# Ten chunks of two blocks and three of four in the stream of a graph layer, in place of six and five

### Which function is being tuned?

```python
# x: 4096 x 256, adj: 4096 x 4096 (sparse, float32), 8 experts of 256 x 256
xn  = layernorm(x)
m   = (adj > 0)
inc = adj + m / max(sqrt(rowsum(m * m)), 1e-12)
x   = x + (inc @ xn) / rowsum(inc)
y   = layernorm(x)
w   = softmax(y @ W_gate + b_gate) - 0.25 * sigmoid(y @ W_thr + b_thr)
w   = w * (w >= 0);  w = w / rowsum(w)          # 1 where the sum is 0
x   = x + sum over e of w[:, e] * (y @ W_exp[e] + b_exp[e])
```

### Which lines change?

`X_BLOCKS` gives the blocks of each chunk of the shared stage. The 32 blocks are cut into 13 chunks in place of 11. Chunks 6 to 9 cover blocks 12 to 19 in twos; in the kernel before, chunks 6 and 7 covered them in fours. Blocks 20 to 31 are cut in fours in both.

```diff
-X_BLOCKS = [2] * 6 + [4] * 5
+X_BLOCKS = [2] * 10 + [4] * 3
 SHARED = 2
 STEPS = []
 for n, blocks in enumerate(X_BLOCKS):
     STEPS.append((sum(X_BLOCKS[:n]), blocks, tuple(range(SHARED))))
 X_CHUNKS = len(STEPS)
...
 FIRST_TICK = -X_CHUNKS
...
 OTHERS_AFTER = 7
```

### What does the profiler show before the change?

The page is one execution under the profiler, slowest core; times in us unless marked ns, Lnnn a source line. Parts: engine busy times, 40 slices in busy tenths (PEclk is TensorE's granted clock), DMA queues, the critical chain, the costliest instruction groups (busy, mean ns, idle before and its releaser), DMA issues.

```text
span 115.6 us, 2451 instructions; the slowest of 8 cores (112.4 to 115.6 us)
## 1 busy us (share of the span) xinstructions
PE 104.4 (90%) x767; PEld 95.1 (82%) x767; DVE 89.5 (77%) x171; ACT 61.5 (53%) x122; POOL 33.3 (29%) x54
## 2 busy tenths in 40 slices
PE   3969699696999999999979799999999999999980
PEld 1328799686999999999979699989898899888870
DVE  1468999698999576298799799689999891677882
ACT  4257999189999999793999502531440011101100
POOL 6345564247136058309042500005300200010000
PEclk9999999999999999999999999999999999999998
DMA  1999997738499999999500000000000002000101
GB/s 26 250 232 247 349 303 274 276 89 332 145 252 346 300 262 333 333 333 363 234 30 0 6 3 0 0 3 6 0 0 0 0 0 96 3 0 0 45 0 45
DMA packets 6109, 15.94 MB, mean 138 GB/s; under 512 B 1072, under 2 KB 1608, under 8 KB 6096
## 3 DMA queue, kind: packets, MB, share of 16 engines
q1 hardware_dynamic: 6096, 15.79, 44.2%
HBM read 15.26 MB, written 0.52 MB: 137 GB/s over the span
## 4 chain that ended last, share of the span: by engine, by line
PE 34%; ACT 20%; DMA 17%; issue 11%; POOL 7%; DVE 7%; ACTq 1%; DVEq 0%; SPq 0%; POOLq 0%
PE bank L1073 15%; DMA adj_in<-adj_shared 8%; ACT x_in L530 8%; DMA adj_in<-adj_late 6%; PE bank L994 5%; ACT adj_hi L521 5%; PE bank L996 5%; PE bank L995 5%; ACT xn_hi L532 4%; DMA x_in<-x_all 3%; POOL b_parts L467 2%; POOL agg_sum L481 1%; PE bank L998 1%; PE bank L999 1%; DVE stats L682 1%
## 5 line engine op out<-in xcount | busy, mean ns | idle before, releaser
L994 PE MATMUL bank<-xn_hi,adj_hi 128*128 128x258 f32 x128 | 37.0, 289 | 4.3 <-DVE xn_lo L687 4.3
L996 PE MATMUL bank<-xn_hi,adj_lo 128*128 128x258 f32 x128 | 36.1, 282 | 0.0
L995 PE MATMUL bank<-xn_lo,adj_hi 128*128 128x256 f32 x128 | 36.0, 281 | 0.0
L994 PEld LDWEIGHTS bank<-xn_hi,adj_hi 128*128 128x128 f32 x128 | 24.1, 189 | 5.6 <-issue 5.3
L998 PE MATMUL bank<-xn_hi,mask 128*128 128x258 f32 x96 | 27.1, 282 | 0.0
L999 PE MATMUL bank<-xn_lo,mask 128*128 128x256 f32 x96 | 27.0, 281 | 0.0
L995 PEld LDWEIGHTS bank<-xn_lo,adj_hi 128*128 128x128 f32 x128 | 24.2, 189 | 0.3
L996 PEld LDWEIGHTS bank<-xn_hi,adj_lo 128*128 128x128 f32 x128 | 24.2, 189 | 0.0
L521 ACT ACTIVATE adj_hi<-adj_in 128x1024 fp32r<-128x1024 f32 (+1 forms) x19 | 17.4, 918 | 11.4 <-DMA adj_in<-adj_shared 5.6
L701 DVE TENSOR_TENSOR adj_lo<-adj_in,adj_hi 128x1024 fp32r<-128x1024 f32 (+1 forms) x19 | 20.0, 1052 | 3.4 <-ACT adj_hi L521 3.4
L999 PEld LDWEIGHTS bank<-xn_lo,mask 128*128 128x128 f32 x96 | 18.1, 189 | 0.0
(11 more groups left out here) (98 smaller groups left out, 133.4 us busy)
## 6 DMA issues: line engine op xcount, KB each, us to landing
adj_in<-adj_late SPq DMA_DIRECT2D x8, 512.0 KB, 11.9
x_in<-x_all SPq DMA_DIRECT2D x5, 512.0 KB, 7.1
adj_in<-adj_shared SPq DMA_DIRECT2D x5, 512.0 KB, 8.4
x_in<-w_exp SPq DMA_DIRECT2D x4, 512.0 KB, 13.1
x_in<-x_all SPq DMA_DIRECT2D x6, 256.0 KB, 6.0
adj_in<-adj_shared SPq DMA_DIRECT2D x6, 256.0 KB, 7.5
x<-x_own SPq DMA_DIRECT2D x1, 512.0 KB, 10.7
out<-x SPq DMA_DIRECT2D x4, 128.0 KB, 2.2
```

Source lines behind the costliest of these rows:

```text
L994: nc.tensor.matmul(agg[g][:, 0:DX], a_hi, x_hi, start=start, stop=False)
L995: nc.tensor.matmul(agg[g][:, 0:D], a_hi, x_lo, start=False, stop=False)
L996: mm = nc.tensor.matmul(agg[g][:, 0:DX], a_lo, x_hi, start=False, stop=stop)
```

### How fast was the old version?

| what | before |
|---|---|
| time, median of 3 | 116.86 us |
| time of the profiled execution | 117.15 us |
| its span, slowest core (core 3) | 115.6 us |
| spans of the other cores | 112.4 to 114.2 us |
| PE busy | 104.4 us, 90% |
| DVE / ACT / POOL busy | 77% / 53% / 29% |
| PE busy in 20 to 25 us and 25 to 30 us, core 3 | 3.98 and 3.75 of 5.00 us |
| the same, core 0 | 4.87 and 4.22 of 5.00 us |
| the same, core 1 | 4.50 and 4.59 of 5.00 us |
| what the DMA engines moved in 15 to 20 us, core 3 | 283 GB/s |
| the same, 20 to 25 us | 206 GB/s, busy share 0.59 |

### Did it help?

The edit saved 0.83% of the run time.

| what | before | after |
|---|---|---|
| time, median | 117.03 us (20 runs) | 116.19 us (20 runs) |
| ratio, 95% interval | 1 | 0.9917 (0.9890 to 0.9944) |
| time of the profiled execution | 117.15 us | 116.82 us |
| its span, slowest core | 115.6 us (core 3) | 115.3 us (core 1) |
| spans of the other cores | 112.4 to 114.2 us | 112.6 to 114.5 us |

The account below looks back on a forecast made before the run. It took TensorE, busy 90% of the span and level with ScalarE and VectorE, as limit on core 3. Of 2.27 us idle, 1.1 us stays; 116.86 - 1.2 gives about 115.6 us, range 114.2 to 117.2.

Parts of the forecast that it names:

- the sum from TensorE's idle time: Shared stage, core 3: TensorE idles 2.27 us around first chunks of four blocks; 1.1 us stays, about 1.2 us gained.
- The first mechanism: Loads of x and adj up to block 15 issue some 4 us sooner, removing VectorE's 0.93 us wait and most of ScalarE's.
- VectorE's wait of 0.93 us for x: Statistics of chunk 7, ahead of the xn_lo TensorE wants, wait 0.93 us for late x; the change should remove this.
- The transition: At chunk 10, 1.28 us of statistics, double mask and adj_lo still precede xn_lo; 1.1 us of TensorE idle left standing.
- What ScalarE won and kept: ScalarE runs ahead of before, biases and late loads start earlier, so about 1.2 us on core 3 survives to the end.
- The risk that was named: Small loads and x_own, 512 KB, go ahead of x of blocks 18 and 19; 1.9 us stall, 118.7 us if nothing won.

### Why the prediction came out right in direction and range, and where a step of it missed

**The main cause.** The kernel got faster by 0.97 us (ratio 0.9917, 0.9890 to 0.9944). What changed on the path that sets the end is ScalarE's waiting for adj. ScalarE splits each block of adj into its high part. Between its starts on block 12 and on block 20 it stood idle for adj for 1.01 us in the mean of the cores, 2.59 us on the slowest; after the change it was 0.07 us. The adj of blocks 12 to 15 no longer stands in the queue behind a load of x that waits for room in the ring (issued at 8.6 to 10.3 us in place of 12.2 to 13.1 us). So ScalarE starts on block 20 0.56 us earlier in the mean and on block 28 0.21 us earlier (38.16 for 38.37 us), and in all 16 cores before and after, the end comes 74.4 to 74.8 us after ScalarE starts on the biases of the experts (b_parts), right behind block 28.

This accounts for the gain in the mean of the cores. What makes up the rest of the 0.97 us, which is that of the slowest core, is not shown. It takes the finer transfers and the finer chunks of the engines together. With the engines' chunks of the change and the transfers of before the ratio was 0.9997 (0.9960 to 1.0034). With the transfers of the change and the engines' chunks of before, the small loads in their old place, it was 1.0033 (0.9993 to 1.0073). With both, the small loads in their old place too, it was 0.9949 (0.9910 to 0.9988). The first and the last of these intervals overlap, but the mean spans are 0.38 us apart (0.16 to 0.60 us). The pair is not the only way to such a gain: with VectorE alone reordered the mean span fell by 0.23 us, with the change and the small loads in their old place by 0.31 us, and these two cannot be told apart. One trace each of four kernels on that chip goes the same way. ScalarE's waits for adj from block 12 to block 24 add up, in the mean of the cores, to 0.58 us with VectorE reordered (mean span -0.23 us), 0.75 us with the change and the small loads in their old place (-0.31 us), 0.94 us with the engines' chunks alone (+0.07 us) and 1.77 us with the transfers alone and the small loads early (+0.88 us). In the two traces of the result it is 1.27 us before and 0.67 us after.

**The path.** The prediction took the sum from TensorE's idle time: 2.27 us around the first chunks of four on the slowest core, of which 1.1 us were to stay. This is the step that missed. The gaps shrank from 0.91 to about 0.50 us on the usual core, and by more on two cores, but they do not set the end. With the 0.50 us that were left, the same sum would have given 1.8 us, and 0.97 us came. When VectorE alone was reordered in the kernel before, so that TensorE had no such gap on five cores and at most 0.52 us on the others, the mean span fell by only 0.23 us (ratio 0.9977, 0.9947 to 1.0008). When instead one step of ScalarE, the making of b_rows (the experts' biases set out in rows), was moved behind the splitting of adj and of the experts' weights for the late stage, with every TensorE gap of the shared stage left in place, the mean span fell by 0.85 us (ratio 0.9942, 0.9903 to 0.9980). TensorE is busy for 90% of the span, and still its idle time in the middle is in good part the slack of another engine's chain. After the change it idled 0.64 us less from 20 to 40 us in the mean of the cores and 0.31 us more from 40 to 60 us: closed at 25 us, the gap opens at 35, 50 or 59 us.

**The first mechanism held.** The prediction said that the loads of x and adj up to block 15 would be issued some 4 us sooner, and that VectorE's wait of 0.93 us for x and most of ScalarE's wait for adj would go. For adj it held: blocks 12 to 15 are issued at 8.67 and 9.82 us on the slowest core after, at 12.75 us on the slowest core before, and ScalarE's wait of 2.59 us ahead of block 12 on that core is gone. For x it was too broad: blocks 12 to 15 had been issued at 6.84 us before and are at 6.72 and 8.06 us after; blocks 16 and 17 went from 12.38 to 9.37 us, and blocks 18 and 19, now behind the small loads, from 12.38 to 14.16 us. The wait of 0.93 us is gone, and TensorE has no idle time from 20 to 30 us on any core. VectorE works its queue in program order in the timelines shown here. The Trainium skill says so of ScalarE and VectorE in "TensorE: Matmul & The Clock Gate", section "Architectural detail: the array is 16× 32×32, not 1× 128×128"; the traces agree: with the transfers of the change under the engines' chunks of before, statistics waited 2.41 us for x on one core, and the xn_lo behind them followed only then, with no wait of its own.

**The transition stays, at 0.5 us.** The prediction left 1.1 us of TensorE's gaps standing for the change to chunks of four at block 20; 0.50 to 0.56 us were measured on all eight cores. It was mis-sized by taking half of the slowest core's two gaps.

**What ScalarE won and kept.** The prediction said that ScalarE would be ahead and that this would survive to the end. It was ahead by 0.56 us at block 20, and 0.35 us of that were given back in the wait for the adj of blocks 24 to 27, 2.27 us on the slowest core. That transfer stands behind a load of x that waits for room in the ring, before the change and after it. It was issued at 26.03 to 26.41 us, where it had been 26.14 to 28.62 us, but it landed no sooner: at 33.65 us in the mean (33.52 us before), at the latest at 35.57 us (35.59 us before). Why it takes longer to land was not tried. With the small loads put back (9 runs against 26 of before on the same chip) the mean span is 0.31 us shorter (0.11 to 0.50 us) and the slowest core 0.46 us (-0.02 to 0.93 us). Whether the cores also lie closer together than before stays open, as these two figures do not differ by more than their scatter.

**The risk that was named.** The prediction feared that the small loads and x_own (512 KB), going ahead of the x of blocks 18 and 19, would cost up to 1.9 us. A wrong reading entered it: x_own stands behind the whole loop of loads and did not move, so its 1.9 us were no risk. The small loads did move, and the danger was real under another cut: with chunks of four for the engines, the small loads ahead of the x of blocks 18 and 19 cost about 1.1% more than behind it (1.0141 against 1.0033, each against the kernel before on its own chip). With chunks of two only one pair is needed at a time, and the change took no such stall.

**The size.** 1.2 us were forecast for the slowest core and 0.97 us came. The nearness is luck: the term was taken from TensorE's gaps, of which 1.8 us went from 20 to 40 us and not 1.2 us, and the gain that the traces explain is ScalarE's earlier progress, 0.21 us in the mean of the cores in the two traces and 0.31 us over many runs with the small loads put back. (116.86 less 1.2 is 115.7 us and not the 115.6 us that the prediction gives.)

### What carries over to other kernels?

An idle stretch of the busiest engine is worth its length only if nothing downstream is waiting for something else; look for the event of another engine to which the end keeps a fixed distance on every core, here 74.4 to 74.8 us, and price a change by what it does to that event. Cut transfers and the work that frees their ring in the same steps: either half alone brought nothing here that stands out of the scatter. With one in-order queue for transfers, list what stands behind each ring wait, as a finer cut may take away the first of these waits and leave the later ones.

### What did the runs show of the hardware?

With the transfers of the change under the engines' chunks of before, the small loads early, three cores had a gap of PE of 2.10 to 2.46 us in one piece between 22 and 25 us. On these three the mean granted clock was 0.67 to 0.78 of full speed from 24.5 to 27 us and 0.50 to 0.56 from 27 to 29 us, the lower of the two levels (1.2 GHz) for most of that stretch. On the core with the gap of 2.46 us it was back at 1.00 from 29 us; PE had started 11 matmuls in 2 us instead of 19. With VectorE alone reordered the same came on one core later in the program (windows of core 5: stretch, its length, busy us of PE, PEld, DVE, ACT and POOL, granted clock, share of DMA, GB/s), behind a gap of 2.19 us that ended at 60.66 us:

```profile
61.50:64.50 3.00, 3.00 (x19) 3.00 (x16) 2.97 (x5) 2.79 (x6) 0.93 (x1) 0.50 0.00 0
65.00:67.00 2.00, 2.00 (x19) 2.00 (x19) 1.45 (x3) 0.63 (x2) 0.44 (x1) 1.00 0.00 0
```

A gap of 1.38 us near 23 us on another core of the former run cost no clock, nor did one of 2.14 us near 9 us in the run with b_rows later. A level of 1.2 GHz for a TensorE that has been idle is what the Trainium skill describes in "TensorE: Matmul & The Clock Gate", section "What's actually happening"; the four cores agree with it in the level, and the last gap shows that the length of the gap alone does not decide.
